# Small products on 64-row tiles, part of the inversion on another engine, and new orders

### Which function is being tuned?

```python
Sk = jnp.einsum('bhij,bhj->bhi', S, k_t)
S = a * (S - b * Sk[..., :, None] * k_t[..., None, :]) + b * v_t[..., :, None] * k_t[..., None, :]
o = jnp.einsum('bhij,bhj->bhi', S, q_t)
```

### Which lines change?

The Gram products, the solve, its use on the queries and the update of the state work on tiles of 64 rows and 64 columns: the stationary operand is block-diagonal over four sequences instead of two, so each matmul covers two of the earlier ones. The product that reads the state keeps its 32-row tiles. For this the keys are masked four ways instead of two (KP and ktm, on ScalarE), and the inverses are loaded into tiles four wide. GpSimd takes over two products of the eights and two of the whole inverse, the key ends and the decay of the state from VectorE; VectorE takes over the scaling into xq. Several products move to other PSUM banks, the order of the stages is new on every engine, and the pipeline is one turn shorter. The masks of a chunk's keys are made a turn later. The core of the diff (the new orders of GpSimd and TensorE are shown, those of the other engines and of the head are left out):

```diff
+        pm4 = sb("pm4", [P, 4])
...
-        KP = sb("KP", [P, H8, 2, 2, STEPS])
+        KP = sb("KP", [P, H8, 2, 4, STEPS])
...
-        tpa = sb("tpa", [P, 2, H, 2, 2, STEPS])
+        tpa = sb("tpa", [P, 2, H, 2, 4, STEPS])
...
-        ktm = sb("ktm", [P, 2, D])
+        ktm = sb("ktm", [P, H8, 2, 2, Q32])
...
-                    sp.dma_start(tpa[p, m & 1, :, :, b % 2].rearrange("s h k t -> s (h k) t"),
+                    sp.dma_start(tpa[p, m & 1, :, :, b % 4].rearrange("s h k t -> s (h k) t"),
...
+            def eights_c(m):
+                pool.wait_ge(eights_2, m + 1)
+                left(nc.gpsimd, 0, 4)
+                left(nc.gpsimd, 1, 4).then_inc(eights_3, 1)
+
+            def whole_a(m):
+                pool.wait_ge(eights_ready, m + 1)
+                right(nc.gpsimd, 0, 8).then_inc(whole_1, 1)
+
+            def key_ends(m):
+                pool.wait_ge(tok_ready, m + 1)
+                pool.wait_ge(ktm_ready, m)
+                nc.gpsimd.tensor_tensor(kt[:].rearrange("p (h j) -> p h j", h=H), raw[:, m & 1].rearrange("p (h j) -> p h j", h=H),
+                                 over(tok[:, m & 1, 2], DH), ALU.mult).then_inc(kt_ready, 1)
+
+            def whole_c(m):
+                if at_an_end(m):
+                    pool.wait_ge(whole_2, m + 1)
+                left(nc.gpsimd, 0, 8).then_inc(whole_3, 1)
...
+            def state_decayed(m):
+                pool.wait_ge(gc_ready, m + 1)
+                nc.gpsimd.tensor_tensor(S_old[:].rearrange("p g o i -> p g (o i)"), S[:].rearrange("p g o i -> p g (o i)"),
+                                 over(gcs[:], 2 * DH), ALU.mult).then_inc(s_decayed, 1)
...
             def turn(n):
-                at(n + 1, newton_steps)
                 at(n + 1, gates)
+                at(n + 1, pack_scales)
+                at(n, eights_c)
+                at(n, whole_a)
+                at(n, key_ends)
+                at(n, whole_c)
+                at(n + 3, rstd_of_a)
+                at(n - 1, state_decayed)
                 at(n, chunk_decays)
-                at(n - 3, x_out)
-                at(n + 1, pack_scales)
-                at(n - 2, rstd_of_c)
-                at(n + 3, rstd_of_a)
+                at(n + 2, newton_steps)
+                at(n - 1, rstd_of_c)
...
+            def masked_keys(m):
+                for x in range(4):
+                    last = nc.scalar.activation(ktm[:, :, x % 2, x // 2], kt[:].rearrange("p (c j) -> p c j", c=H8),
+                                                ACT.Identity, scale=pm4[:, x:x + 1])
+                last.then_inc(ktm_ready, 1)
...
+            def keep_kp(m):
+                if at_an_end(m):
+                    act.wait_ge(kq_turned, m + 1)
+                for x in range(4):
+                    last = nc.scalar.activation(KP[:, :, :, x].rearrange("p c d s -> p (c d) s"),
+                                                KQ[:, m % 3, KQ_K].rearrange("p c d t -> p (c d) t"), ACT.Identity,
+                                                scale=pm4[:, x:x + 1])
+                last.then_inc(kp_ready, 1)
...
+            def half(r):
+                return slice(r * 2 * Q32, (r + 1) * 2 * Q32)
+
             def solve(m, h0, which, rows, bank):
                 for h in range(h0, h0 + H8):
-                    for r in range(QUADS):
-                        last = nc.tensor.matmul(bank[quad(r), h * DH:(h + 1) * DH],
-                                                tpa[quad(r), m & 1, h % 2 * H8 + h // 2, which].rearrange("p o t -> p (o t)"),
-                                                rows[quad(r), h * DH:(h + 1) * DH], start=True, stop=True)
+                    for r in range(HALVES):
+                        last = nc.tensor.matmul(bank[half(r), h * DH:(h + 1) * DH],
+                                                tpa[half(r), m & 1, h % 2 * H8 + h // 2, which].rearrange("p b t -> p (b t)"),
+                                                rows[half(r), h * DH:(h + 1) * DH], start=True, stop=True)
                 return last
 
-            def groups(half):
-                for c in range(half * H8 // 2, (half + 1) * H8 // 2):
+            def groups(part):
+                for c in range(part * H8 // 2, (part + 1) * H8 // 2):
                     for d in range(2):
-                        for r in range(QUADS):
-                            yield c, d, quad(r), slice((2 * c + d) * Q32, (2 * c + d + 1) * Q32)
-
-            def update(half):
-                for c, d, rows, cols in groups(half):
-                    pair = slice(c * Q32, (c + 1) * Q32)
-                    last = nc.tensor.matmul(ps_qk[rows, cols], ktm[rows, d, pair], W[rows, pair], start=True, stop=True)
+                        for r in range(HALVES):
+                            yield c, d, half(r), slice((2 * c + d) * Q32, (2 * c + d + 1) * Q32)
+
+            def update(part):
+                for c, d, rows, cols in groups(part):
+                    last = nc.tensor.matmul(ps_tr[rows, cols], ktm[rows, c, d].rearrange("p r j -> p (r j)"),
+                                            W[rows, c * Q32:(c + 1) * Q32], start=True, stop=True)
                 return last
 
-            def read_states(m, half):
-                spread = ps_c0[:].rearrange("p (k c d t) -> p k c d t", k=2, c=H8, d=2)
-                for c, d, rows, cols in groups(half):
-                    last = nc.tensor.matmul(spread[rows, :, c, d], S[rows, 2 * c + d].rearrange("p o i -> p (o i)"),
+            def read_states(m, part):
+                spread = ps_qk[:].rearrange("p (k c d t) -> p k c d t", k=2, c=H8, d=2)
+                for c in range(part * H8 // 2, (part + 1) * H8 // 2):
+                    for d in range(2):
+                        for q in range(QUADS):
+                            rows = slice(q * Q32, (q + 1) * Q32)
+                            last = nc.tensor.matmul(spread[rows, :, c, d], S[rows, 2 * c + d].rearrange("p o i -> p (o i)"),
+                                                    KQ[rows, m % 3, :, c, d], start=True, stop=True)
+                return last
+
+            def gram_of(m, part):
+                for c, d, rows, cols in groups(part):
+                    last = nc.tensor.matmul(ps_tr[rows, cols], KP[rows, c, d].rearrange("p x s -> p (x s)"),
                                             KQ[rows, m % 3, :, c, d], start=True, stop=True)
                 return last
 
-            def gram_of(m, half):
-                for c, d, rows, cols in groups(half):
-                    last = nc.tensor.matmul(ps_c1[rows, cols], KP[rows, c, d].rearrange("p o s -> p (o s)"),
-                                            KQ[rows, m % 3, :, c, d], start=True, stop=True)
-                return last
 
...
-            def spread_decays(m):
-                if at_an_end(m):
-                    pe.wait_ge(raw_ready, min(m + 3, NT))
-                    pe.wait_ge(state_ready, m)
-                nc.tensor.matmul(ps_qk[:, 0:H], sel[:].rearrange("p h j -> p (h j)"), gcm[:, m & 1], start=True, stop=True).then_inc(gc_done, 1)
...
+            def spread_decays(m):
+                pe.wait_ge(vb_ready, min(m + 3, NT))
+                nc.tensor.matmul(ps_vg[:, 0:H], sel[:].rearrange("p h j -> p (h j)"), gcm[:, m & 1], start=True, stop=True).then_inc(gc_done, 1)
...
             def turn(n):
-                at(n - 2, attention_out)
+                at(n - 3, gate_up_2)
+                at(n + 1, gram_low)
+                at(n - 3, gate_up_0)
+                at(n - 1, solve_low)
+                at(n - 3, gate_up_1)
                 at(n - 1, spread_decays)
-                at(n - 1, read_high)
-                at(n + 2, project_qk)
-                at(n + 1, gram_low)
-                at(n - 4, turn_hq)
-                at(n - 3, turn_xq)
-                at(n + 1, gram_high)
-                at(n - 1, solve_low)
-                at(n - 3, gate_up_0)
                 at(n - 1, solve_high)
-                at(n - 3, gate_up_1)
+                at(n - 4, down_low)
                 at(n - 1, attend_low)
-                at(n - 3, gate_up_2)
+                at(n - 4, down_high)
                 at(n - 1, attend_high)
-                at(n - 4, down_low)
-                at(n - 1, update_high)
                 at(n + 2, project_vg)
                 at(n - 1, turn_o)
+                at(n - 1, update_high)
+                at(n - 1, update_low)
                 at(n + 3, turn_xn_a)
-                at(n - 1, update_low)
-                at(n - 4, down_high)
+                at(n - 1, attention_out)
                 at(n, read_low)
+                at(n + 3, project_qk)
+                at(n, read_high)
+                at(n - 2, turn_xq)
+                at(n - 3, turn_hq)
+                at(n + 2, gram_high)
...
+            def x_out(m):
+                if at_an_end(m):
+                    dve.wait_ge(x_taken, m + 1)
```

(279 more changed lines are left out.)

1101 lines of the change are left out of this document (455 added, 646 removed).

### What did one profiled run look like?

The page is one execution under the profiler, slowest core; times in us unless marked ns, Lnnn a source line. Parts: engine busy times, 40 slices in busy tenths (PEclk is TensorE's granted clock), DMA queues, the critical chain, the costliest instruction groups (busy, mean ns, idle before and its releaser), DMA issues.

```text
span 1556.2 us, 97899 instructions
## 1 busy us (share of the span) xinstructions
PE 1410.6 (91%) x44194; PEld 943.2 (61%) x44194; DVE 1377.6 (89%) x3549; ACT 751.3 (48%) x2387; POOL 652.3 (42%) x1740
## 2 busy tenths in 40 slices
PE   4689999999999999999999999998998999999886
PEld 2466666666666666566656656665665666666553
DVE  6889899999999999899989989999889999999953
ACT  4355445545544554454455454454455455444331
POOL 4543534444444444344435335344444444433210
PEclk8689999999999999999999999999999999999998
DMA  4333343243334333323433423432432432332310
GB/s 123 63 65 59 58 78 67 52 79 73 57 69 78 72 54 73 77 53 68 79 58 61 78 61 59 78 75 45 78 73 46 79 76 54 68 78 55 58 30 10
DMA packets 450818, 101.85 MB, mean 65 GB/s; under 512 B 407264, under 2 KB 433504, under 8 KB 450400
## 3 DMA queue, kind: packets, MB, share of 16 engines
q1 hardware_dynamic: 450400, 95.59, 32.3%
HBM read 53.59 MB, written 41.94 MB: 61 GB/s over the span
## 4 chain that ended last, share of the span: by engine, by line
DVE 49%; DMA 18%; PE 14%; issue 10%; SPq 4%; ACT 2%; POOL 2%; DVEq 0%; ACTq 0%; POOLq 0%
DMA lane<-gram_dram 16%; DVE prod L379 5%; PE ps_f L1002 4%; DVE prod L372 4%; DVE S L1635 3%; DVE mid L1331 3%; DVE ta L1337 3%; DVE qh_r L1313 3%; SPq L444 2%; DVE ta L1626 2%; DVE rd L1461 2%; DVE ta L1640 2%; DVE rg L1471 2%; DVE KQ L1523 2%; DVE ss L1518 2%
## 5 line engine op out<-in xcount | busy, mean ns | idle before, releaser
L1002 PE MATMUL ps_f<-wguT,xqT 128*128 128x512 f32 (+1 forms) x768 | 365.0, 599 | 4.5 <-ACT hqT L636 3.7
L541 POOL TENSOR_TENSOR newton<-ss,rn 128x32 f32<-128x32 f32 x192 | 61.6, 321 | 431.1 <-DVE rn L1600 414.1
L1009 PE MATMUL ps_c<-wdT,hqT 128*128 128x256 f32 (+1 forms) x768 | 214.1, 407 | 2.0 <-ACT hqT L636 1.1
L1002 PEld LDWEIGHTS ps_f<-wguT,xqT 128*128 128x128 f32 x768 | 134.1, 194 | 96.8 <-issue 69.6
L1009 PEld LDWEIGHTS ps_c<-wdT,hqT 128*128 128x128 f32 (+1 forms) x768 | 131.3, 190 | 39.6 <-issue 22.7
L969 PEld LDWEIGHTS ps_c<-R,tpa 32*32 32x32 f32 x8192 | 87.0, 107 | 96.3 <-issue 95.8
L989 PE MATMUL ps_c<-KQ,S 32*32 32x32 f32 x8192 | 100.7, 198 | 47.9 <-DVE S L1635 44.1
L785 ACT COPY oxT<-ps_c 128x256 f32<-128x256 f32 x64 | 23.8, 372 | 235.0 <-PE ps_c L943 234.8
L1078 PE MATMUL ps_qk<-wprojT,oxT 128*128 128x512 f32 x256 | 134.8, 650 | 1.8 <-issue 1.2
L969 PE MATMUL ps_c<-R,tpa 32*32 32x16 f32 x8192 | 101.7, 181 | 37.1 <-issue 26.2
L969 PEld LDWEIGHTS ps_tr<-W,tpa 32*32 32x32 f32 x8192 | 81.6, 106 | 84.3 <-issue 83.7
(11 more groups left out here) (171 smaller groups left out, 3413.0 us busy)
## 6 DMA issues: line engine op xcount, KB each, us to landing
gram_dram<-gram SPq DMA_DIRECT2D x64, 256.0 KB, 3.2
lane<-gram_dram SPq DMA_DIRECT2D x64, 256.0 KB
ta_dram<-ta SPq DMA_DIRECT2D x64, 256.0 KB
tpa<-ta_dram SPq DMA_DIRECT2D x512, 32.0 KB, 2.9
xc<-in_x SPq DMA_DIRECT2D x64, 128.0 KB
xa<-in_x SPq DMA_DIRECT2D x64, 128.0 KB, 4.4
out_dram<-outb SPq DMA_DIRECT2D x64, 128.0 KB
wprojT<-in_w_proj SPq DMA_DIRECT2D x1, 800.0 KB, 4.9
```

The source lines that it names most:

```text
L541: own.step(nc.gpsimd.tensor_tensor(newton[:], ss[:], rn[:], ALU.mult))
L1002: last = nc.tensor.matmul(FFN_BANKS[i][:, 0:hi - lo], xqT[:, c, :], wguT[:, c, lo:hi], start=(c == 0), stop=(c == KC - 1))
L1009: last = nc.tensor.matmul(ps_c1[:, 0:D], hqT[0:w, c, :], wdT[0:w, c, :], start=(c == 0), stop=(c == FC - 1))
```

### How long did it take before?

| | |
|---|---|
| device time, median of 3 | 1564.7 us (1564.3 to 1571.59) |
| profiled execution: time | 1557.99 us |
| profiled execution: span | 1556.2 us |
| PE busy | 1410.6 us (91%), 44194 matmul records |
| DVE (VectorE) busy | 1377.6 us (89%), 3549 instructions |
| ACT (ScalarE) busy | 751.3 us (48%) |
| POOL (GpSimd) busy | 652.3 us (42%) |
| mean granted TensorE clock | 0.964 of full speed |
| chain that ended last, by engine | DVE 49%, DMA 18%, PE 14%, issue 10% |

### What was expected?

VectorE and TensorE were taken to bind together at 24.3 us a turn; less 2.3 us saved on TensorE gives 22.0, or 1,410 us over 64 turns, with drain gains and new waits offsetting; range 1,335 to 1,490 us.

### Did it help?

The edit cost 3.8% of the run time.

The changed kernel takes 1627.12 us (median of 4 runs, 1622.04 to 1629.97) against 1567.33 us (4 runs) for the kernel before, timed beside it: a ratio of 1.0376, 95% interval 1.0336 to 1.0416. It is slower by 3.8%, outside the forecast range of 1,335 to 1,490 us and on its other side.

What follows compares the result with a forecast made beforehand.

Steps and rivals of the forecast that it cites:

- the small blocks on TensorE: Eight blocks a turn, read as bound by records; half the records save 1.5 to 3.0 us a turn, 2.3 taken.
- the steady turn: Starting point of the sum: 24.3 us for one chunk, the time divided by the 64 chunks.
- One turn less of drain: At the kernel's end: the shorter pipeline gives a little more, which new waits take back; no size given.
- a fall by 3.3 us a turn: VectorE busy time, from 21.5 to about 18.2 us a turn, as six operations go to GpSimd and one comes back.
- GpSimd and ScalarE: Busy time a turn: GpSimd may gain 5 us and stays below 16; ScalarE gains some 2 and stays below 14.
- TensorE as the longer side: After the change TensorE needs about 19.7 us a turn, more than VectorE's about 18.2.
- The wait of VectorE for the gate product: VectorE waiting on TensorE, 4.3 us in four turns before; it shortens as TensorE's time falls.
- The slower side: Inversion's six VectorE-GpSimd crossings stall VectorE: 2.3 us gain lost, about 0.8 us a turn added, 1,615 us; slower: chance 0.07.

### Why was the prediction wrong?

The forecast was 1,410 us, 1,335 to 1,490; the changed kernel took 1627.12 us, against 1567.33 for the one before.

**The step that failed: the small blocks on TensorE.** A turn, the time of one chunk, has eight of them: two halves each of the Gram products, the solve, its use on the queries and the update. The prediction read the equal times of a block with 16 and with 32 moving columns (0.73 and 0.75 us for 64 records) as a pace by records. From it followed that half the records save 1.5 to 3.0 us a turn, and 2.3 were taken off. Measured, a block of 32 records takes 1.11 us, and the eight blocks went from 5.5 to 8.3 us a turn (from 200 to 1400 us, each record counted from the end of those before it): 2.78 us more. The observation was sound, the moving columns do not set the pace; the conclusion was not, since a third size changed with the tile: the columns of the stationary operand. The table has the time from one block's start to the next piece of work, and the pace within blocks from the starts of single records: the median time, from 200 to 1400 us, in which each tile at work starts one record.

| tile | tiles at work | block to next work, us / records | ns a record on its own tile |
|---|---|---|---|
| 32 rows, 32 columns (use on the queries, before) | 4 | 0.66 / 64 | 32 |
| 64 rows, 32 columns (run with half the columns) | 2 | 0.61 / 32 | 32 |
| 64 rows, 64 columns (after) | 2 | 1.04 / 32 | 58 |
| 64 rows, 64 columns, one tile after the other | 1 | 1.76 / 32 | 58 |

Twice the rows cost nothing, 32 ns in both. Twice the columns cost 58 against 32. And of the larger tile only two fit on the diagonal instead of four, so the halved number of records is cancelled by the halved number of tiles side by side, and what is left is the price of the columns. That 0.73 us for 64 records is a time with four tiles at work at once was not in the prediction.

The Trainium skill, "TensorE: Matmul & The Clock Gate", section "LDWEIGHTS (loading the stationary operand)", says that the time of a weight load goes with the columns and not with the contraction rows, about P / 1.2 ns for P columns; an estimate by it is 27 ns for 32 columns and 53 for 64. These runs agree that rows do not count and that 32 columns more cost about 26 ns; a whole record, load and product, takes some 5 ns more than the estimate in both sizes. The load records of the traces last 110 and 135 ns (medians, 64 rows with 32 and with 64 columns) and overlap, so they don't part the load from the rest of a record. The Trainium skill, "TensorEngine Tiling (Array Packing)", section "Key Properties", says that different tiles can load and multiply in parallel; the run with all records of one tile ahead of the other's, 1.83 us a block against 1.11 in turn, agrees.

**The main cause of the slower time is this block price.** With the tiles alone put back to 32 rows and 32 columns, all else as changed, the kernel took 0.976 of the time of the kernel before (1550.22 against 1588.37 us); with the tiles alone changed in the old kernel it took 1.025 of it. TensorE was idle for 1.40 us of a turn of 22.86 us before and for 0.01 after. The 2.78 us that the blocks cost more filled that, TensorE's other work shrank by 0.34 us a turn, and the turn grew by the rest, 1.03 us: 65 of the 72 us between the two profiles. The 0.34 us are about what the clock was worth: before, 34 of the 1200 us went by at 1.2 GHz, an estimated 17 us lost or 0.3 a turn; after, none. The new order moved single pieces by as much, the output projection from 1.17 to 0.87 us a turn, so this last split is not shown.

**The turn, too long at the start.** The sum started from 24.3 us as the steady turn. That was the whole span divided by 64; between the decay scans the turn was 22.86 us. One turn less of drain was expected to give a little; from the last scan to the end it was 92.2 us before and 91.8 after.

**VectorE, right in its level, too large in its fall.** The forecast was a fall by 3.3 us a turn, from 21.5 to about 18.2. It is 18.6 (934 of 1200 us, in a turn of 23.89), but from 20.9 in the steady part before, a fall of 2.3; the two misses partly cancel. The durations of its instructions, added up, did fall by 3.1 us a turn (24.5 to 21.4); they overlap, and busy time counts an overlap once. The fall bought nothing in this kernel, because TensorE has no idle time left.

**GpSimd and ScalarE, right in size.** Below 16 and below 14 us a turn were forecast; they stand at 14.6 and 13.2. But it was wrong to leave GpSimd out of what binds. It waits for VectorE several times a turn (in the changed kernel 67 times for mid, 63 for ta and 60 for tok, in 64 chunks). With half the stationary columns in the solve and its use on the queries, which shortens four of the eight blocks, GpSimd is on 58% of the chain and the turn is 22.63 us; with the tiles put back the turn is 22.75 us, where TensorE was busy for 21.3. So even with the gain on TensorE that the prediction took, 22.0 us a turn would probably not have been reached. Which of the hand-overs holds it was not tried.

**TensorE as the longer side, right** and more so than forecast, at 23.9 us a turn and not 19.7: it is 93% of the chain. The wait of VectorE for the gate product, 4.3 us in four turns before, is 0.0 after.

**The slower side, near in its time by luck and wrong in its reason.** As its strongest way to a slower time the prediction had 1,615 us, from stalls of VectorE at the crossings between it and GpSimd. VectorE does wait there. Its waits from 200 to 1400 us of the changed kernel (us in total, times, longest):

```profile
DVE qx_amax L1345 <- ACT xn_c L843: 58.4, 50, 1.2
DVE S L1639 <- PE ps_tr L1029: 49.5, 50, 1.0
DVE outb L1599 <- PE ps_c L1060: 48.8, 50, 1.2
DVE mid L1386 <- POOL prod L362: 45.5, 50, 0.9
```

That is 0.9 us a turn behind GpSimd's product (the last row), close to the 0.8 us of the prediction, while TensorE runs through without a gap. With the same crossings and the old tiles VectorE waited as long there (47.2 us, 52 times), and the kernel was faster than before.

### What carries over to other kernels?

A larger tile that halves the number of matmuls also halves how many work side by side and widens each stationary operand: price a block by columns of the stationary operand and tiles in flight, not by records. Equal times at two moving widths rule out the moving side only; before a change of tile shape, measure one block in the new shape. And on an engine with little idle time, a block that grows is paid in turns, whatever another engine saves.

### What did the runs show of the hardware?

A block of 64-row, 64-column records takes 1.11 us when neighbours alternate between two tiles and 1.83 us when all of one tile come first; the order of independent records alone is worth 0.7 us a block. Contraction rows of a small tile were free, and so were 16 more moving columns: a record on its own tile took 32 to 33 ns with 32 stationary columns and 58 with 64, whether it had 32 or 64 rows (at 32 columns), 16 or 32 moving columns, and whether the tiles took turns or not (at 64). In the run with one tile after the other TensorE was busy in the whole stretch from 200 to 1400 us by the records, and yet its mean granted clock there was 0.92 (184 us of it at 1.2 GHz, the rest at 2.4), against 1.00 where the two tiles worked together. Why it fell is open.
